# The last nine pieces of a DRAM-to-DRAM node copy move in runs of one row

**Profiler page.** One profiled execution on the slowest core, in us unless ns is written; L12 is line 12 of the kernel. 1 busy time (PEld: TensorE's weight loads), 2 busy tenths in 40 slices (PEclk: granted clock), 3 DMA queues, 4 the chain that ended last, 5 costly groups with the idle time before them and its releaser, 6 DMA issues. The chain is left out here.

```text
span 1964.1 us, 25761 instructions
## 1 busy us (share of the span) xinstructions
PE 1665.9 (85%) x7871; PEld 1283.3 (65%) x7871; DVE 1598.1 (81%) x2355; ACT 1283.5 (65%) x1789; POOL 1170.7 (60%) x1274
## 2 busy tenths in 40 slices
PE   4577579999998999998666676645999999999996
PEld 3465458888887888885333333324888888888885
DVE  4668546776767988987999999994888888888886
ACT  2334336665656989896888888872666666666664
POOL 7448346676776834433555555557777577765553
PEclk9789889999999999999999999987999999999998
DMA  9999999999997999974999999964665522322111
GB/s 347 342 347 412 343 359 349 339 340 336 340 275 155 241 370 392 366 251 162 357 360 361 372 388 356 363 237 127 166 171 140 147 91 91 91 82 74 57 50 37
DMA packets 185832, 500.08 MB, mean 255 GB/s; under 512 B 26163, under 2 KB 79313, under 8 KB 185440
## 3 DMA queue, kind: packets, MB, share of 16 engines
q1 hardware_dynamic: 128160, 373.62, 52.1%
q0 software_dynamic: 47136, 73.62, 16.6%
q10 hardware_dynamic: 10400, 51.20, 6.9%
HBM read 320.80 MB, written 233.11 MB: 282 GB/s over the span
## 5 line engine op out<-in xcount | busy, mean ns | idle before, releaser
L611 POOL DMA_INDIRECT scratch_y<-sums,k_target x196 | 313.6, 1600 | 160.2 <-issue 67.3
L1090 PEld LDWEIGHTS d_pN<-k_ident,d_r 128*128 128x128 f32 x784 | 91.4, 142 | 255.1 <-ACT d_r L1110 188.4
L1121 ACT ACTIVATE d_o<-d_u,d_free 128x256 f32<-128x256 f32 x392 | 203.5, 590 | 70.9 <-POOL d_free L1158 70.8
L1090 PE MATMUL d_pN<-k_ident,d_r 128*128 128x128 f32 x784 | 121.6, 278 | 125.3 <-DVE d_u L1184 120.1
L1094 PE MATMUL d_pN<-d_y,d_free 128*128 128x512 f32 x392 | 203.2, 600 | 0.8 <-DMA d_y<-scratch_y 0.8
L931 DVE TENSOR_TENSOR d_part_l<-pT,d_part_h 128x1024 fp32r<-128x1024 f32 x98 | 119.9, 1224 | 85.5 <-ACT d_part_h L865 85.5
L865 ACT ACTIVATE d_part_h<-pT 128x1024 fp32r<-128x1024 f32 x98 | 100.4, 1026 | 135.5 <-PE pT L821 121.7
L254 POOL DMA_INDIRECT k_ring<-in_x,k_src x100 | 120.6, 1206 | 72.7 <-PE pT L282 44.2
L1155 POOL TENSOR_TENSOR d_free<-d_free,k_minus_half 128x8 f32<-128x8 f32 (+1 forms) x100 | 163.9, 1639 | 0.2
L1184 DVE SCALAR_TENSOR_TENSOR d_u<-d_pN,d_free,k_base 128x256 f32<-128x256 f32 x392 | 160.9, 472 | 0.0
L1669 ACT ACTIVATE e_gate<-pG,k_gate_b 128x512 f32<-128x512 f32 x142 | 94.4, 682 | 72.7 <-PE pG L65 72.7
(11 more groups left out here) (327 smaller groups left out, 5309.0 us busy)
## 6 DMA issues: line engine op xcount, KB each, us to landing
scratch_h<-d_h SPq DMA_DIRECT2D x153, 512.0 KB, 6.8
out<-d_o SPq DMA_DIRECT2D x97, 520.0 KB, 5.3
k_ring<-scratch_y SPq DMA_DIRECT2D x98, 512.0 KB, 8.7
d_y<-scratch_y SPq DMA_DIRECT2D x98, 512.0 KB, 7.3
scratch_y<-in_x ACTq DMA_DIRECT2D x25, 2000.0 KB, 21.6
k_ring<-scratch_h SPq DMA_DIRECT2D x78, 512.0 KB, 5.5
d_h<-scratch_h SPq DMA_DIRECT2D x75, 512.0 KB, 6.7
attr<-in_attr_t SPq DMA_DIRECT2D x25, 512.0 KB, 15.2
```

Of the source, the lines that this page charges most:

```text
L611: pool.indirect_dma_start(out=A["y"], out_offset=bass.IndirectOffsetOnAxis(ap=K.target[:, t:t + 1], axis=0), in_=K.sums[:, t], in_offset=N ...
L1090: pe.matmul(pN[k % 4][:, j, cc * P:(cc + 1) * P], r[:, k % 4, cc, j * P:(j + 1) * P], K.ident[:], is_transpose=True, start=j % 2 == 0 and ...
L1121: last = act.activation(o[:, k % 4, j, 0:F], u[:, k % 3, j], ACT.Identity, bias=nb[:, n, j:j + 1], scale=rs[:, n, J + j:J + j + 1])
```

**Timings so far.**

| what | value |
|---|---|
| median of 3 runs | 1966.46 us (1960.6 to 1967.27) |
| profiled execution, its span | 1966.01 us, 1964.1 us |
| TensorE, VectorE, ScalarE, GpSimd busy | 85%, 81%, 65%, 60% |
| ScalarE's DMA queue (q10) | 10400 packets, 51.20 MB, 6.9% of 16 engines |
| issue of a piece, least / median / most | 557 / 557 / 7356 ns |
| a piece from issue to landing, least / median / most | 10.9 / 21.6 / 48.9 us |
| issues of the copy, first and last start | 0.7 us, 247.6 us |

**Reference program.**

```python
# layer 0, x is 50000 x 256 float32
edge_feat = gelu((x[src] + edge_attr) @ W_pre + b_pre) * bases
aggr = segment_sum(edge_feat, dst, num_segments=50000)
y = x + aggr
h = relu(bn(y @ W1 + b1, g1, be1))
h = relu(bn(h @ W2 + b2, g2, be2))
x = layernorm(x + y + h)
# layer 1: a relational message pass with gates on the same edges, then
x = layernorm(x + layer1(x, src, dst, rel))
```

**Change tried.** Pieces 0 to 15 are cut as before: 16 groups, each with 25 contiguous runs of five rows (5 KB). Pieces 16 to 24 are cut into 16 groups of 125 runs of one row (1 KB). Bytes, queue, order of issue, semaphores and waits are the same.

```diff
 def copy_piece(act, A, K, S, n):
-    y, x = (A[name][n * S.piece:(n + 1) * S.piece, :].rearrange("(c e j) f -> e c (j f)", e=16, j=5) for name in ("y", "x"))
+    run = 5 if n < S.first_pieces else 1
+    y, x = (A[name][n * S.piece:(n + 1) * S.piece, :].rearrange("(c e j) f -> e c (j f)", e=16, j=run) for name in ("y", "x"))
     act.dma_start(y, x).then_inc(K.copied, 16)
```

**Outcome.** Run time went up by 1.3%.

The kernel after takes 1989.45 us as the median of 4 runs (1985.51 to 1992.9), the kernel before 1965.19 us (1960.6 to 1967.27). The ratio is 1.0126, with a 95% interval of 1.0098 to 1.0154: slower by 24.3 us. The profiled execution took 1992.9 us, its span 1991.0 us.

The account below looks back on a forecast made before the run. Around the change, transfers and a ScalarE stall were taken to bound the kernel, not arithmetic; from layer 1 on, TensorE. 1966.5 + 28 (later start) - 9 (returned) = 1985.5 us; predicted 1986 us, range 1954 to 2015.

Parts of the forecast that it names:

- estimate of 52 ns for 1 KB: Copy's 1 KB packets: put between 41 ns a KB in 5 KB packets and the scatters' 83 ns for 0.8 KB.
- 75 us beside the scatters: Copy of the last nine pieces: 18,000 packets at 52 ns over 16 engines, 58 us alone, about 75 us beside scatters.
- ScalarE free near 276 us: Before layer 1: ScalarE free about 67 us after 209, so layer 1 starts about 28 us later.
- Some 9 us: Layer 1, from 250 us: TensorE time now lost to the copy, busy 40.88 of 50 us to 300, comes back.
- 28 - 9 = 19 us: Whole kernel: layer 1 starts about 28 us later, some 9 us come back, added to 1966.5 us.
- condition for 1957 us: ScalarE's queue and layer 1: limit on transfers or bytes, no longer stall, 9 us come back; chance of faster 0.22.

**Why the prediction was right, and where its steps were off.**

**The cause, and its step.** The prediction was that ScalarE's queue takes only so much outstanding copy, counted in descriptors, that five times as many runs fill it, and that ScalarE then stands until nearly the whole copy has moved. The hold came: the last four issues held ScalarE for 38.84 us in place of 14.65, earlier pieces for 7 to 10 us each, and layer 1 started at 281.33 us in place of 248.39. This hold is the main cause of the 24.3 us. With the old runs of 5 KB and ScalarE made to wait for the copy, layer 1 started at 282.67 us and the kernel lost 26.8 us, ratio 1.0137 against the change's 1.0126.

**The kind of limit.** It is not bytes or transfers: a piece in 5 KB runs was taken in 0.56 us with 6.7 MB and 3.3 pieces outstanding, while pieces in 1 KB runs were held until 2.4 to 3.1 MB and 1.2 to 1.5 pieces were left. In 25 KB runs, a fifth of the packets, the nine pieces went in without a hold. But that 1 KB runs reach the limit with every piece was too strong. The first two went in at 0.56 us, and the number of packets outstanding when a held issue was let go was 1533 to 1630 in the kernel before and 2335 to 3110 in the kernel after. Without the piece just let go it was near 1,100 in both at first (1117 and 1214; 1013 to 1094), but 319 to 493 at the last three holds after. So a count of packets or descriptors fits best, and what exactly is counted stays open.

**The price of a packet.** The prediction's estimate of 52 ns for 1 KB met 51.5. The Trainium skill, "DMA: Bandwidth & Descriptors", section "Specifications", puts the smallest transfer for line rate at 512 B. In this trace run sizes above that still differ, for a copy inside device memory in a stretch where other queues keep the DMA engines busy too: runs of 1 KB took 51.5 ns a KB, those of 5 KB 41. No run here moved either size alone.

**The length of the hold.** The prediction put the copy at 75 us beside the scatters, and ScalarE free near 276 us. The copy took about 88 us (205 to 293 us, with a last 84 of 18,144 packets trailing to 305), as scatters and loads had 26.7% and 15.7% of the engines from 205 to 281 us, where 58 us of copy in 75 leaves them 23%. ScalarE was let go when 1.2 pieces were left rather than one, at 281 us. The late start was 33 us and not 28.

**What comes back.** Some 9 us were to return as layer 1 no longer meets the copy. Between the third and the thirteenth block the lag fell from 33.88 to 22.19 us, so 11.7 us came back. The two misses nearly cancel by luck: 28 - 9 = 19 us was forecast, 32.9 - 11.7 is 21.

**What carries the rest to the end.** TensorE is busy 100.00 of 100 us from 300 to 400 us in the kernel after and 99.50 before, so the lag stays, at 22.2 us up to the 66th of 98 blocks. Another 3 us are lost by the last block (25.4 us), which the prediction had not seen: between 520 and 600 us product copies waited 20.2 us for stores, before 0.3. With the 5 KB runs and ScalarE made to wait, the lag stayed at 22.3 us, so these 3 us need not come from the hold; why they came stays open. The scatters that ran ahead during the hold bring nothing: GpSimd later waits 53.0 us for VectorE's variance, where it waited 9.1 before.

**The way to a faster kernel.** The prediction had a condition for 1957 us: the queue's limit counts transfers or bytes, and small packets only let layer 1's loads and stores pass the copy. The queue held them, but the second half is borne out. With seven of the nine pieces issued one after every third block of layer 1, the product copies waited 52.6 us for layer 1's stores with 5 KB runs and 7.3 us with 1 KB runs; from 300 to 350 us a store landed in 19.8 us and in 10.1. The gain was lost both ways: with 1 KB runs two holds cost ScalarE 35.7 us, and with 5 KB runs, without any hold, the kernel was 1.0040 of before all the same. So the 9 us were not to be had by an early start alone.

**What 1 KB runs cost without the long hold.** With issues spread among layer 1's blocks, 1 KB and 5 KB runs stood 4.7 us apart with whole pieces and 10 us with pieces cut into five parts, and in both the 1 KB kernel was still held at some issues. These differences are net: holds, dearer packets and, with the parts, scatters that came later stand on one side, shorter waits for stores on the other (3.9 against 61.0 us with the parts). They are well below 24.3 us, which does not fit a cost of 1 KB runs that is the same wherever they are issued; no run had 1 KB runs with no hold at all, and what a dearer packet costs by itself is not settled.

**What to carry to other kernels.**

A DMA issue is cheap only while its queue has room: before cutting a large background copy into shorter runs, look at the issue rows of the engine that starts it, and at what stands behind them in that engine's program. If the issuing engine feeds the critical path, put the issues where the queue has drained, or cut fewer, longer runs, and check that large packets do not then delay the loads and stores of the next stage. When all DMA engines are busy, moving the copy earlier or later shifts its cost between holds, stores and loads; what counts is which of them leaves the bounding engine idle.

**What the runs showed of the hardware.**

- An issue can last far longer than its 0.56 us: 19.24 us for a single 2 MB piece in 1 KB runs issued during layer 1, 8.78 us for a part of 0.4 MB, and ScalarE starts nothing that stands behind it in its program (one activation waited 18.3 us).
- Larger packets slow the other queues. With the last nine pieces in 25 KB runs GpSimd's scatters took 29.9 us to land from 230 to 262 us, with 5 KB runs 11.2, and loads 18.9 against 9.4 us. The Trainium skill, "DMA: Bandwidth & Descriptors", section "Queues, rings and completion order", says that an engine takes its queues in turn, a whole packet at a time; these landing times agree with that.
- Beside small packets loads and stores landed sooner, yet the copy moved no less. From 300 to 350 us, with one part of 400 rows for each block, loads of layer 1 took 7.4 us to land beside 1 KB runs and 16.4 beside 5 KB runs, stores 8.9 and 18.0. In the same stretch 1 KB runs moved 4.74 MB of the copy beside 9.74 MB of SyncE's queue, 5 KB runs 4.10 beside 11.34, while ScalarE was held at issues with the 1 KB runs.
